# Attention's inverse roots and copy of v moved, and the order of downward products and filter combination in the experts changed

### What is the reference?

```python
# attention
q = jnp.exp(rmsnorm(q, rms_scale)); k = jnp.exp(rmsnorm(k, rms_scale)); v = xv_ @ Wv.T
g = jax.nn.sigmoid(xg @ Wg.T)
A = lam * A + k_t v_t ;  z = lam * z + k_t          # scan over t
att = (q_t A) / (q_t . z)
x = x + (g * att) @ Wo.T
# experts: 8 of them, each takes the 1024 tokens with the largest probability
selected = x_flat[idx]
h = gelu(einsum('ecd,edf->ecf', selected, W1) + b1)
out_e = einsum('ecf,efd->ecd', h, W2) + b2
output = zeros.at[idx].add(vals * out_e)
# filter of the convolution (computed beside the experts)
at_roots = c_scale * (k00 - k01 * k10 / (1 + k11))
```

### What does the change do?

In attention the copy of v out of PSUM moves from behind ScalarE's ten scalings to behind the seventh. The second set of transposes that spread the inverse roots (for k), and VectorE's multiplication with them, move from step 5 to step 6, and on TensorE ahead of the step's value products instead of behind them. In the experts TensorE's `down(e)` comes right behind `up(e)`, ahead of `find` and `turn`; VectorE weighs the outputs of an expert first and does lists, one-hot operands, weights and the filter's parts after; the sixteen parts are spread over the first five experts instead of over seven. TensorE waits for the combination's end before it uses it, which was implied before.

```diff
--- before.py
+++ after.py
@@ -630,6 +630,9 @@
                         ins.then_inc(S["actK" if i < per else "kend"], 1)
                         if not last and i < TILES:
                             new_token(b + 1, i)
+                        if i == 6:
+                            act.wait_ge(S["v"], b + 1)
+                            nc.scalar.copy(flat(v), two_banks(2)).then_inc(S["vsb"], 1)
 
                 def operands(b, first, last):
                     act.wait_ge(S["knear"], b + 1)
@@ -638,8 +641,6 @@
                     if not last:
                         act.wait_ge(S["turned"], 2 * b + 2)
                     decayed(b, last)
-                    act.wait_ge(S["v"], b + 1)
-                    nc.scalar.copy(flat(v), two_banks(2)).then_inc(S["vsb"], 1)
                     act.wait_ge(S["vT"], b + 1)
                     nc.scalar.copy(vT[:, :], two_banks(6)).then_inc(S["vTsb"], 1)
                     if not first:
@@ -873,8 +874,8 @@
                             for n in range(k_, k_ + 4):
                                 mm(PS[:, 4 + n // 4, P * (n % 4):P * (n % 4) + P], state[:, n, :], qin[:, P * n:P * n + P],
                                    start=(n % 4 == 0), stop=False, skip_group_check=True)
-                        if k_ == 4 and not last:
-                            roots(b + 1, 0, False)
+                        if k_ in (4, 6) and not last:
+                            roots(b + 1, k_ // 2 - 2, False)
                         if k_:
                             values(k_ - 1)
                         if k_ == 0:
@@ -884,8 +885,6 @@
                             squares(b + 1)
                         if k_ == 2:
                             spread_sums(b, last)
-                        if k_ == 5 and not last:
-                            roots(b + 1, 1, False)
                     pe.wait_ge(S["maskA"], KS // 2 * (b + 1))
                     pe.wait_ge(S["maskB"], KS // 2 * (b + 1))
                     values(KS - 1)
@@ -1034,8 +1033,8 @@
                             if not last:
                                 root_mean(stm, b + 1)
                             gate(b)
-                        if k_ in (4, 5) and not last:
-                            scaled(b + 1, k_ - 4)
+                        if k_ in (4, 6) and not last:
+                            scaled(b + 1, k_ // 2 - 2)
                     stc.close()
 
                 nc.vector.memset(hs[:, 0:1], 0.0)
@@ -1541,7 +1540,7 @@
         per = NT // CHUNKS
         s_H = [m.sem(f"H{c}") for c in range(CHUNKS)]
         acc_v = acc.rearrange("(n p) c -> p n c", p=P)
-        PARTS = (1, 1, 1, 2, 4, 4, 3, 0)
+        PARTS = (2, 3, 3, 4, 4, 0, 0, 0)
         AHEAD = 3
         with nc.Block() as block:
             @block.sync
@@ -1626,18 +1625,6 @@
                 st = Steps(dve, m.sem("combine"))
                 for e in range(EXPERTS):
                     u = e % 2
-                    if e + AHEAD < EXPERTS:
-                        take_list(e + AHEAD)
-                    if e + AHEAD + 1 < EXPERTS:
-                        places(e + AHEAD + 1)
-                    for j in range(PARTS[e]):
-                        combine(dve, st, part // 8, part % 8)
-                        part += 1
-
-                    if e + 1 < EXPERTS:
-                        if e:
-                            dve.wait_ge(s_out, 2 * e)
-                        weights(e + 1)
                     dve.wait_ge(s_wt, e + 1)
                     after(dve, s_scatter[u], ADDS * (e // 2))
                     for h in range(2):
@@ -1646,6 +1633,17 @@
                             c = 4 * h + t
                             ins = nc.vector.tensor_scalar(y[u][:, c, :], po[h][:, t, :], wt[u][:, c:c + 1], None, ALU.mult)
                         ins.then_inc(s_out, 1)
+                    if e + AHEAD < EXPERTS:
+                        take_list(e + AHEAD)
+                    if e + AHEAD + 1 < EXPERTS:
+                        places(e + AHEAD + 1)
+                    if e + 1 < EXPERTS:
+                        if e:
+                            dve.wait_ge(s_out, 2 * e)
+                        weights(e + 1)
+                    for j in range(PARTS[e]):
+                        combine(dve, st, part // 8, part % 8)
+                        part += 1
 
                 def chunk_stats(c):
                     dve.wait_ge(s_H[c], 16)
@@ -1727,11 +1725,11 @@
                 turn(0)
                 for e in range(EXPERTS):
                     up(e)
+                    down(e)
                     if e + AHEAD < EXPERTS:
                         find(e + AHEAD)
                     if e + 1 < EXPERTS:
                         turn(e + 1)
-                    down(e)
                 spectrum_pe(pe)
 
 
@@ -2299,6 +2297,7 @@
 
     def on_pe(pe):
         pe.wait_ge(done["waves"], 32)
+        pe.wait_ge(done["k"], 2)
         for v in range(2):
             for t in range(4):
                 c = slice(P * t, P * t + P)
```

### What did one profiled run look like?

One profiled execution on the slowest core, in us unless ns is written; L12 is line 12 of the kernel. 1 busy time (PEld: TensorE's weight loads), 2 busy tenths in 40 slices (PEclk: granted clock), 3 DMA queues, 4 the chain that ended last, 5 costly groups with the idle time before them and its releaser, 6 DMA issues. The chain is left out here.

```text
span 1587.0 us, 25999 instructions
## 1 busy us (share of the span) xinstructions
PE 1294.7 (82%) x9497; PEld 1019.0 (64%) x9497; DVE 1008.5 (64%) x2245; ACT 654.2 (41%) x1207; POOL 384.2 (24%) x264
## 2 busy tenths in 40 slices
PE   7847999889889969977699869884937999957886
PEld 5625777767677747762599858763736888834443
DVE  2626777777777734446899866665165688854453
ACT  3446656665765424432799622221210010014332
POOL 0012322231232100000000057888612222401111
PEclk7868999999999979998555569887978999979998
DMA  3000000000000001113100013334451000000001
GB/s 139 1 15 1 2 2 0 0 0 0 0 0 0 1 14 34 40 40 104 11 0 0 0 56 63 50 65 133 79 125 73 0 1 0 0 0 21 26 26 34
DMA packets 60139, 45.86 MB, mean 29 GB/s; under 512 B 13656, under 2 KB 54571, under 8 KB 59051
## 3 DMA queue, kind: packets, MB, share of 16 engines
q1 hardware_dynamic: 48356, 36.33, 7.5%
q0 software_dynamic: 11264, 8.66, 3.8%
q10 hardware_dynamic: 454, 0.01, 0.0%
HBM read 27.94 MB, written 17.04 MB: 28 GB/s over the span
## 5 line engine op out<-in xcount | busy, mean ns | idle before, releaser
L1575 POOL DMA_INDIRECT ex_sel<-rows,moe_lists x64 | 78.3, 1224 | 420.7 <-DVE moe_lists L1610 401.5
L1363 PE MATMUL banks<-moe_W,all_LM 128*128 (+1 forms) x512 | 117.2, 424 | 13.3 <-DVE all_LM L1460 13.3
L1363 PEld LDWEIGHTS banks<-moe_W,all_LM 128*128 128x128 f32 x512 | 112.3, 331 | 14.6 <-issue 10.8
L1502 POOL DMA_INDIRECT acc<-moe_y,moe_lists x64 | 108.3, 1692 | 30.0 <-issue 18.6
L2404 PE MATMUL banks<-sc_YF,sc_inv 128*128 128x256 f32 x448 | 99.7, 384 | 5.6 <-ACT all_HX L2432 5.6
L2432 ACT COPY all_HX<-banks 128x512 f32<-128x512 f32 x32 | 17.9, 591 | 198.7 <-DVE all_stats L2514 105.1
L2404 PEld LDWEIGHTS banks<-sc_YF,sc_inv 128*128 128x128 f32 x448 | 86.0, 193 | 18.6 <-issue 6.7
L1020 DVE TENSOR_TENSOR at_pm<-banks,at_see 128x768 f32<-128x768 f32 x64 | 58.2, 951 | 51.2 <-PE banks L836 51.2
L668 ACT COPY at_pm<-banks 32x128 f32<-32x128 f32 (+1 forms) x192 | 56.5, 294 | 80.6 <-PE banks L836 78.8
L836 PE MATMUL banks<-at_qc,at_kc 32*128 32x128 f32 x1280 | 73.8, 291 | 13.9 <-ACT at_pm L668 9.2
L836 PEld LDWEIGHTS banks<-at_qc,at_kc 32*128 32x128 f32 x1280 | 59.6, 186 | 34.0 <-ACT at_pm L668 11.6
(11 more groups left out here) (512 smaller groups left out, 3165.7 us busy)
## 6 DMA issues: line engine op xcount, KB each, us to landing
tok_tok<-in_x SPq DMA_DIRECT2D x4, 1024.0 KB, 8.8
acc<-all_HX SPq DMA_DIRECT2D x16, 256.0 KB, 2.3
rows<-rl_xn SPq DMA_DIRECT2D x16, 256.0 KB, 2.4
ex_W<-in_L_ffn_W SPq DMA_DIRECT2D x16, 256.0 KB
out<-ff_yo SPq DMA_DIRECT2D x16, 256.0 KB, 2.2
all_LM<-in_c_fwd SPq DMA_DIRECT2D x1, 2816.0 KB, 10.1
sc_inv<-in_c_inv SPq DMA_DIRECT2D x1, 2816.0 KB, 9.1
ex_sel<-rows,moe_lists POOLq DMA_INDIRECT x64, 2.9
```

Of the source, the lines that this page charges most:

```text
L1363: ins = nc.tensor.matmul(ps[u][:, q, :], R[u][:, P * q:P * q + P], W2[:, i * 4 + u, :, :].rearrange("p a b -> p (a b)"), start=True, stop= ...
L1502: nc.gpsimd.indirect_dma_start(acc, bass.IndirectOffsetOnAxis(ap=lists[:, e, c:c + 1], axis=0), y[e % 2][:, c, :], None, compute_op=ALU.ad ...
L1575: nc.gpsimd.indirect_dma_start(sel[e % 2][:, c, :], None, rows, bass.IndirectOffsetOnAxis(ap=lists[:, e, c:c + 1], axis=0)).then_inc(s_gat ...
```

### What were the times without the change?

| | |
|---|---|
| median of three runs | 1584.48 us |
| profiled execution, its own time | 1588.77 us |
| span of the profile | 1587.0 us |
| mean granted TensorE clock | 0.858 |
| TensorE busy | 1294.7 us (82%) |
| VectorE busy | 1008.5 us (64%) |
| ScalarE busy | 654.2 us (41%) |
| GpSimd busy | 384.2 us (24%) |

### Did it help?

The edit saved 1.3% of the run time.

The kernel takes 1562.51 us after the change (median of four runs, 1558.37 to 1565.92) against 1582.99 us before (four runs, 1578.42 to 1589.59). The ratio is 0.9865, with a 95% interval from 0.9832 to 0.9899: 20.5 us less. The profiled executions have spans of 1563.6 and 1587.0 us, 23.4 us apart.

A forecast was written before the change was run, and what follows sets the result against it. Attention was bound by TensorE's wait for v and ScalarE's chain, the experts by GpSimd's issuing; 1584.5 us less 8 (attention) and 4 (experts) gave 1572.5, predicted as 1573 us, range 1563 to 1583.

The forecast's parts named there:

- the experts' issuing: Experts: GpSimd issuing gathers and scatters back to back sets the pace; stops removed, less slower scatters and a new wait, leave 4 us.
- earlier combination brings nothing by itself: Experts: TensorE ends well ahead of the sums, so the spectrum stays hidden and combining the filter earlier gains nothing.
- The stop of GpSimd for the first outputs: Experts: GpSimd's 4.07 us stop is removed by downward products right behind the upward ones; about 2 us back through slowed scatters.
- The wait ahead of expert six: Experts: the 4.63 us stop for expert six's outputs goes, but six must wait 2.7 us for five's sums to land.
- the 2 us that this was to bring: Experts: one of the two terms in 2 + 2 = 4 us, from expert six's 4.63 us stop becoming a 2.7 us wait.
- The slowing of the first scatters: Experts: VectorE's one-hot operands, which slowed gathers ahead of the first stop, now slow scatters that count; about 2 us back.
- The copy of v: Attention: v out before TensorE ends the previous batch's output projection; first 16 of 40 products 1.6 us earlier, about 0.8 us left.
- The 1.6 us: Attention: TensorE's idle time per batch until v is copied, read as 1.61 us; the first 16 products start that much earlier.
- 8 to 9 us were forecast: Attention: the copy of v and the later roots together, eight batches at 1.1 us.
- about 0.3 us forward: Attention: moving step five's 1.09 us transposes behind step six's scores brings step six's masks and the exponential of k forward.
- The way to the other side: Experts: packed combination slows GpSimd's issuing, holds outputs back 2 to 3 us an expert; then 1590 us; slower by over 1%: 0.04.
- TensorE's freed time: Part of the slower case, 1590 us: time freed on TensorE comes back as a lower granted clock.

### Why the prediction missed low

The kernel went from 1583.0 to 1562.5 us, 20.5 us less. Forecast was 1573 us, between 1563 and 1583, 12 us less: the right way, but little over half of the size, and the time fell just under the range.

**The main cause of the gain** is two independent things of about equal size. In attention it is the earlier copy of v: put into the kernel before by itself it gave 1569.4 against 1583.3 us, and with the later roots beside it 1573.9 against 1584.8 us. In the experts it is the new order of TensorE's and VectorE's work together with the packing of the filter's sixteen parts into the first five experts: these two by themselves gave 1572.2 against 1583.3 us. Attention's two edits together gave 10.9 us and the experts' two 11.1 us, 22.0 us in sum against 20.5 measured for the whole, which the intervals of the ratios, 0.3 to 0.4% to either side, leave room for. In the experts neither of the two parts does it alone: the order with the old spread took 1584.3 against 1583.3 us, the spread with the old order 1585.2 against 1584.8 us.

In the traces, 10.4 us lie between the first copy of hs and the experts' weights. From the first load of weights to the first read of the sums it is 227.7 us after. Before, it was 239.2 us in the profile on which the forecast rests, but about 236 us in all three others of an unchanged experts' stage, so 8.3 us is the fairer gain and 11.5 us holds an accident of that profile. Behind it the experts' change brings 1.8 us more. The three add up to 20.5 us.

**The step that failed most: the experts' issuing.** The sum charged GpSimd's issues with 2 us more and left the earlier combination out, as "earlier combination brings nothing by itself"; so it gave the experts 4 us. Moved alone, the parts do bring nothing, yet with the new order they decide the gain: 8.3 us in this stretch and 1.8 behind it. The terms:

- The stop of GpSimd for the first outputs fell from 4.07 to 0.30 us, as forecast. The wait ahead of expert six became one for sums to land, 2.47 us, and was forecast at 2.7 us. But the 2 us that this was to bring were there in one profile only: the other three of an unchanged experts' stage already had a wait of 2.4 to 2.6 us for sums at this place, and no stop of 4.63 us.
- The issues of GpSimd did not get slower by 2 us but faster by 5.3 us, 186.5 to 181.2 us (from 185.5 to 185.8 us in the other three profiles). The slowing of the first scatters came as forecast (those of expert zero were busy for 15.3 instead of 13.0 us), but the gathers won more: 78.3 to 73.6 us. With the old spread and the new order the issues stay at 186.1 us, with the new spread and the old order they are at 181.4 us, so the spread does it. How it does so was read and not tried: summed over the timeline, VectorE's scalar_tensor_tensor instructions of the filter's parts lay beside gathers for 11.5 us before and for 4.8 us after, and more of them beside scatters. The timeline before, at the gathers for expert six:

```profile
1068.53 2.35 POOL L1575 DMA_INDIRECT ex_sel<-rows,moe_lists  x1 [0.30 <-issue]
...
1070.01 1.15 DVE L2208 SCALAR_TENSOR_TENSOR all_LM<-moe_W,moe_tau 128x512 f32<-128x512 f32 x1
1071.08 1.13 DVE L2209 SCALAR_TENSOR_TENSOR all_LM<-moe_W,moe_tau 128x512 f32<-128x512 f32 x1
1071.19 1.88 POOL L1575 DMA_INDIRECT ex_sel<-rows,moe_lists  x1 [0.30 <-issue]
...
1073.37 1.75 POOL L1575 DMA_INDIRECT ex_sel<-rows,moe_lists  x1 [0.30 <-issue]
```

  Gathers that stand alone take 0.94 us. Beside such work a scatter of 1.55 us mostly takes 1.8 to 2.1 us, at most 2.5. Other work of VectorE slows gathers too: beside its one-hot operands some took 1.6 to 2.2 us. The Trainium skill, page "SBUF — State Buffer", section "Who interferes with whom", says that a VectorE instruction with two inputs in SBUF contends with a GpSimd instruction that reads SBUF. The trace agrees on GpSimd's side, where the gathers lose up to 1.4 us each; the VectorE instructions shown here do not: they took 1.14 us in the mean before, and as much with the new spread alone, where none stood beside a gather.
- The load of the filter's forward table, 2.8 MB, was not thought of at all. It goes out when the last part is done. In the profile before, that was at 1106.94 us, 0.9 us before the last gather's issue ended; TensorE waited for the gathered rows until 1114.17 us, and the stop of 4.63 us for outputs followed. In the three other profiles of an unchanged experts' stage the table went out less than 0.1 us before that issue ended, TensorE waited only 1.7 to 1.9 us beyond it, and the stop was not there. With the old order and the new spread the table went out seven us before the end of these gathers' issues, TensorE waited 7.7 us beyond it, and GpSimd stopped 5.69 us. This was read from the traces of these five kernels; no run moved the load there by itself. With the new order and the old spread it fell at 1109.89 us, among the sums of expert five, and GpSimd waited 7.83 us for these to land: this ate the order's gain. With the new order and the new spread it goes out at 1072.07 us, where it holds nothing up: TensorE's next wait for gathers is 5.48 us, and 5.32 us with the load held back. Held back to 1100.65 us in the kernel after the change, it makes the stop ahead of expert six 8.62 us and lengthens the stretch by 5.9 us to 233.7 us; that kernel took 1573.1 against 1584.8 us for the kernel before. The Trainium skill, page "DMA: Bandwidth & Descriptors", section "Queues, rings and completion order", says that each DMA engine takes its queues in turn, a packet at a time. The trace agrees in that a load from one queue delays gathers and sums from another; how the packets alternate no run here shows.

**The copy of v: right in its mechanism, with two of its readings off.** It was forecast that v is out before TensorE needs it, that TensorE starts the first 16 products 1.6 us earlier, then stops for the copy of vT, and that 0.8 us a batch remain. TensorE still stopped 0.58 us for v, since v came out a little later than it was needed, and 1.05 us for vT; a steady batch fell from 55.17 to 54.24 us, 0.9 us. The 1.6 us were read from a batch in which a lowered clock had shortened the wait: at full clock the stop was 2.85 us.

From the first copy of hs to the experts this makes 10.4 us for the whole change and 9.0 us for the copy alone, where 8 to 9 us were forecast, the roots included. That these lie so near is in part luck. Six steady batches at 0.9 us are 5.6 us. The first batch has no output projection to fill the wait: there TensorE stood still 8.0 us and now 5.8 us, and the batch fell by 2.7 us. And two of the steady batches before took 56.80 us, 1.6 more than the others, which is 3.3 us; about 1.2 us were lost behind the last of these batches. The forecast had neither the first batch nor the clock.

**The clock in attention**, which the sum left out, falls in two places. One stretch at the lower level (1.2 GHz) starts about 50 us into a batch, right behind the stop of 2.85 us for v, and makes the batch 1.6 us longer. It is in 8 of the 30 steady batches of the five kernels with the old copy, and in none of the 24 of the four kernels with the early copy. The other starts 37 to 38 us into a batch, two to three us behind a gap of 1.15 us of TensorE ahead of step seven's scores. It is in 19 of the 30 batches with the roots in their old place; with the later roots the gap is gone, and this stretch is in none of 24. The first line is of the first kind, in the kernel before (us, busy time of TensorE, weight loads, VectorE, ScalarE and GpSimd, then granted clock, DMA share and GB/s); the second is a stretch of it without a lowered clock.

```profile
247.60:251.00 3.40, 3.40 (x18) 3.40 (x18) 3.09 (x6) 1.22 (x2) 0.00 (x0) 0.50 0.00 0
400.00:440.00 40.00, 35.06 (x313) 26.95 (x307) 33.33 (x40) 25.30 (x47) 11.94 (x5) 1.00 0.00 0
```

**The inverse roots: the step "about 0.3 us forward" was wrong.** The exponential of k stands 34.90 us after the copy of hs, against 34.87 us before. The scores of step six wait for VectorE's masks of step five, which end no earlier, 32.19 us after the copy of hs before and after; the transposes had stood in time that nobody needed.

```profile
339.60 1.82 DVE L1020 TENSOR_TENSOR at_pm<-banks,at_see 128x768 f32<-128x768 f32 x2 [0.82 <-PE banks L836]
...
332.61 1.82 DVE L1019 TENSOR_TENSOR at_pm<-banks,at_see 128x768 f32<-128x768 f32 x2 [0.82 <-PE banks L837]
```

The later roots alone took 1581.3 against 1583.3 us, a ratio of 0.9997. They do take away the lowered clock behind step seven, but with the old copy this is worth nothing: TensorE then waits for v all the same, and the batch takes 55.2 us with or without it. With the early copy such a batch takes 54.75 to 55.02 us instead of 54.2, so there the roots save 0.5 to 0.8 us in four of six batches. Over the whole of attention the profiles with copy alone and with both differ by 1.3 us. The times do not settle it: both together gave a ratio of 0.9928 (0.9902 to 0.9953), the copy alone 0.9896 (0.9852 to 0.9941).

**The way to the other side** did not come: the packed parts held no output back, since with the new order they stand behind the outputs. With the old order they do hold them back, and the first stop grows from 4.07 to 8.43 us. Nor did TensorE's freed time come back as a lower clock: the mean granted clock was 0.864 after and 0.858 before.

### What carries over to other kernels?

When a change moves the moment at which an engine is done with something, look up which transfer waits for that moment and what stands beside it on the DMA engines then: here one 2.8 MB load cost 6 us in the wrong place and nothing in the right one, and less than a microsecond of its start decided whether the kernel before stopped for 4.6 us. So a stop that is to be removed should be looked up in more than one profile. Where GpSimd issues gathers and scatters back to back, its issue time is part of the critical path, and it depends on what VectorE does beside each; so work that can move should not stand beside gathers. And two changes that bring nothing one by one can bring 11 us together, when each removes the wait that the other leaves.

### What did the runs show of the hardware that was not expected?

- A load of 2.8 MB that goes out 0.9 us before the end of the last gather's issue let TensorE have the gathered rows 6.4 us after that end; with one that went out less than 0.1 us before it, it was 1.7 to 1.9 us.
- GpSimd waits about 2.5 us after its last issue for eight indirect sums to land when nothing stands beside them, and 7.8 to 8.6 us when a load of 2.8 MB goes out among them.
- The granted clock of the first stage, which no kernel here changes, differs between profiles, and the stage's length with it. In five profiles the first copy of hs came at 87.5 to 89.6 us, in four at 93.9 to 94.4 us; all three kernels with both changes of attention are among the four, and whether that is chance no run here shows. The first copy of hs came at 93.86 us in the kernel before and at 88.27 us with the copy of v alone. Windows of both (us, busy time of TensorE, weight loads, VectorE, ScalarE and GpSimd, then the granted clock, DMA share, GB/s):

```profile
40.00:50.00 10.00, 10.00 (x52) 7.58 (x52) 6.46 (x26) 5.56 (x7) 0.00 (x0) 0.81 0.00 1
50.00:60.00 10.00, 10.00 (x40) 7.72 (x38) 6.12 (x20) 3.75 (x5) 0.00 (x0) 0.68 0.01 2
```
```profile
40.00:50.00 10.00, 10.00 (x61) 7.82 (x60) 8.38 (x30) 6.02 (x9) 0.00 (x0) 1.00 0.00 1
50.00:60.00 10.00, 10.00 (x64) 8.09 (x63) 8.38 (x30) 4.89 (x8) 0.00 (x0) 1.00 0.01 2
```

  The first pair is the kernel before, the second the copy of v alone. With TensorE busy in every microsecond of both, the granted clock differs by a fifth to a third. That is nearly 6 us, half of the 11 us between the shortest and the longest run before; stretches counted from an event behind that stage are free of it.
